# Four-layer GNN kernel: scaled edge weights in PSUM with four step banks, and one-hot tiles built by four single-column compares

## The edit

In the equivariant pass the buffer of scaled weights, `pb`, moves from SBUF to PSUM: each of its two halves takes two of the upper four banks. The steps keep the lower four banks, so a step now waits for the add of the step four before it, not eight. In the two SAGE convolutions the one-hots of a quad are made by four instructions of 128 elements, each with one column of destinations as its operand, in place of one instruction over 512. The equivariant pass keeps the one instruction.

```diff
+def one_hot_by_step(dve, s, onehot, b, half):
+
+    for j in range(4):
+        last = dve.tensor_scalar(onehot[:, 4 * half + j], s["iota"][:], s["dstS"][:, bass.ds(4 * b + j, 1)], None, ALU.is_equal)
+    return last
...
@@ sage, vector (compare, one_hots) and sage_second, vector (one_hots)
-                one_hot(dve, s, onehot, b, b % 2).then_inc(onehot_ready, 1)
+                one_hot_by_step(dve, s, onehot, b, b % 2).then_inc(onehot_ready, 1)
...
@@ equivariant
-        pb = sb("pb", [P, 2, 4, 4, 2, 32])
+        pb = [ps[:, 4 + 2 * k:6 + 2 * k, :].rearrange("p b (v f c w) -> p (b v) f c w", v=2, f=4, c=2) for k in range(2)]
...
-                            last = act.activation(pb[:, r % 2, u, f].rearrange("p c w -> p (c w)"),
+                            last = act.activation(pb[r % 2][:, u, f].rearrange("p c w -> p (c w)"),
...
                     for u in range(4):
-                        pe.wait_ge(added, 4 * q + u + 1)
-                        pe.matmul(ps[:, 4 * r + u, 0:MC], onehot[:, 4 * r + u], msg[:, r, u], start=True,
+                        pe.wait_ge(added, 4 * q + u + 5)
+                        pe.matmul(ps[:, u, 0:MC], onehot[:, 4 * r + u], msg[:, r, u], start=True,
                                   stop=True).then_inc(step_done, 1)
...
-                p4, mm = pb[:, r % 2], msg[:, r % 2]
+                p4, mm = pb[r % 2], msg[:, r % 2]
...
-                dve.tensor_tensor(into, into, ps[:, 4 * (r % 2) + u, 0:MC], ALU.add).then_inc(added, 1)
+                dve.tensor_tensor(into, into, ps[:, u, 0:MC], ALU.add).then_inc(added, 1)
```

More of the change, by code:

```diff
@@ L619, in one_hots @@
                 dve.wait_ge(step_done, 4 * b + 4 + CREDIT - U)
-                one_hot(dve, s, onehot, b, half).then_inc(onehot_ready, 1)
+                one_hot_by_step(dve, s, onehot, b, half).then_inc(onehot_ready, 1)
             def add(k, u, tile):
```

## What the kernel has to compute

```python
# SAGE convolution, twice (128 and 256 features)
msg = jnp.take(h, src, axis=0)
agg = jax.ops.segment_sum(msg, dst, num_segments=n_nodes)
cnt = jax.ops.segment_sum(jnp.ones_like(src), dst, num_segments=n_nodes)
h   = agg / jnp.clip(cnt, 1.0)[:, None] @ Wl + bl + h @ Wr

# equivariant layer, MUL = 32
h = SILU_NORM * silu(edge_scalars @ (W_fc1 / 8.0))
weight = h @ (W_fc2 / 8.0)                  # 128 per edge: wA, wC, wD, wB
g0, g1 = f0[edge_src], f1[edge_src]         # 32 and 32x3 per edge
e0, e1 = edge_attr[:, :1], edge_attr[:, 1:] # 1 and 3 per edge
outA = wA * g0 * e0
outB = wB * jnp.einsum('euk,ek->eu', g1, e1) / SQRT3
outC = (wC * g0)[..., None] * e1[:, None, :]
outD = wD[..., None] * g1 * e0[..., None]
mA, mB, mC, mD = (segment_sum(o, edge_dst) * inv for o in (outA, outB, outC, outD))
```

## Where the time went without the edit

| what | value |
|---|---|
| median of 3 runs | 8600.44 us (8594.31 to 8602.81) |
| the profiled execution's own time | 8578.11 us |
| its span | 8576.2 us |
| TensorE matmul, busy | 3077.7 us (36%) |
| VectorE, busy | 4159.0 us (48%) |
| ScalarE, busy | 1674.6 us (20%) |
| GpSimd, busy | 4805.1 us (56%) |
| mean granted TensorE clock | 0.612 of full speed |

### Profiler output for the unedited kernel

The page is one execution under the profiler, slowest core; times in us unless marked ns, Lnnn a source line. Parts: engine busy times, 40 slices in busy tenths (PEclk is TensorE's granted clock), DMA queues, the critical chain, the costliest instruction groups (busy, mean ns, idle before and its releaser), DMA issues. The chain is left out here.

```text
span 8576.2 us, 87943 instructions
## 1 busy us (share of the span) xinstructions
PE 3077.7 (36%) x14090; PEld 2253.1 (26%) x14090; DVE 4159.0 (48%) x11814; ACT 1674.6 (20%) x5575; POOL 4805.1 (56%) x4952
## 2 busy tenths in 40 slices
PE   7888775666665400000000014655655410000000
PEld 6777674444444200000000012333333300000000
DVE  3333334545433334655657755555555613344466
ACT  0110002111110102222223114555555100000000
POOL 5666663666666445455444425555555167766655
PEclk6666666777877655555555556676677655555555
DMA  3333336655555121111111022323322122222211
GB/s 93 85 86 86 86 85 159 187 172 159 166 167 166 23 53 42 33 39 38 34 36 32 19 52 71 79 78 79 79 75 77 43 64 54 47 49 48 50 41 30
DMA packets 409459, 656.54 MB, mean 77 GB/s; under 512 B 144308, under 2 KB 244854, under 8 KB 408916
## 3 DMA queue, kind: packets, MB, share of 16 engines
q0 software_dynamic: 187184, 437.87, 20.3%
q10 hardware_dynamic: 127152, 159.46, 6.2%
q1 hardware_dynamic: 94836, 55.99, 2.5%
HBM read 555.91 MB, written 97.02 MB: 76 GB/s over the span
## 5 line engine op out<-in xcount | busy, mean ns | idle before, releaser
L1315 POOL DMA_INDIRECT mb_rows<-x_tab,mb_idx x906 | 854.7, 943 | 864.3 <-ACT mb_ps L1364 592.4
L1640 POOL DMA_INDIRECT eq_frow<-f_tab,srcS x880 | 849.5, 965 | 743.4 <-DVE eq_msg L1779 446.5
L810 POOL DMA_INDIRECT s_rows<-y_split,srcS x880 | 865.7, 984 | 569.9 <-issue 223.4
L496 POOL DMA_INDIRECT s_rows<-in_x,srcS x880 | 855.6, 972 | 487.3 <-issue 251.9
L1958 POOL DMA_INDIRECT gt_rows<-h_tab,gt_idx x906 | 879.1, 970 | 431.6 <-issue 281.2
L1702 PE MATMUL eq_ps<-eq_msg,eq_onehot 128*128 128x320 f32 x1760 | 878.1, 671 | 649.9 <-DVE eq_onehot L202 577.2
L1662 ACT ACTIVATE eq_pb<-eq_wrow 128x64 f32<-128x64 f32 (+1 forms) x3520 | 869.2, 334 | 757.2 <-DVE eq_msg L1779 486.8
L1690 PE MATMUL eq_ps<-ident,eq_x 128*128 128x128 f32 x49 | 13.9, 288 | 2098.0 <-DMA eq_m<-in_L_gnn_W_l_D 2098.0
L1702 PEld LDWEIGHTS eq_ps<-eq_msg,eq_onehot 128*128 128x128 f32 x1760 | 492.0, 292 | 1035.9 <-DVE eq_acc L1787 778.8
L990 DVE TENSOR_TENSOR s_agg<-s_agg,s_ps 128x256 f32 x880 | 369.9, 420 | 716.5 <-DMA s_es<-in_side 355.5
L883 PE MATMUL s_ps<-s_onehot,s_rows 128*128 128x128 bf16 x5280 | 514.7, 258 | 496.4 <-issue 249.5
(11 more groups left out here) (432 smaller groups left out, 6167.1 us busy)
## 6 DMA issues: line engine op xcount, KB each, us to landing
eq_wrow<-w_tab ACTq DMA_DIRECT2D x223, 264.0 KB
w_tab<-s_wrow ACTq DMA_DIRECT2D x220, 264.0 KB
s_es<-in_side ACTq DMA_DIRECT2D x220, 136.0 KB
mb_rows<-x_tab,mb_idx POOLq DMA_INDIRECT x906
gt_rows<-h_tab,gt_idx POOLq DMA_INDIRECT x906
s_rows<-in_x,srcS POOLq DMA_INDIRECT x880
s_rows<-y_split,srcS POOLq DMA_INDIRECT x880
eq_frow<-f_tab,srcS POOLq DMA_INDIRECT x880
```

What stands on the lines that cost most here:

```text
L496: pool.indirect_dma_start(rows[:, n % SLOTS, :], None, a["x"], bass.IndirectOffsetOnAxis(ap=s["srcS"][:, n:n + 1], axis=0)).then_inc(gathe ...
L810: pool.indirect_dma_start(rows[:, n % SLOTS, :], None, t["ys"], bass.IndirectOffsetOnAxis(ap=s["srcS"][:, n:n + 1], axis=0)).then_inc(gath ...
L1315: pool.indirect_dma_start(rows[:, r, n, :], None, t["x1"], bass.IndirectOffsetOnAxis(ap=idx[:, r, n:n + 1], axis=0)).then_inc(gathered[r][ ...
L1640: pool.indirect_dma_start(frow[:, n % SLOTS, :], None, t["f"], bass.IndirectOffsetOnAxis(ap=s["srcS"][:, n:n + 1], axis=0)).then_inc(gathe ...
```

## Forecast, written ahead of the run

ScalarE was taken to bound the equivariant pass; shorter scalings, 0.56 us a quad over 220 quads, gave about 120 us, some 100 us likeliest, with step banks hidden and compares counted as nothing: 8500 us, range 8445 to 8625.

## Timing with the edit

Run time went up by 3.7%.

The changed kernel takes 8910.38 us (median of 8 runs, 8892.03 to 8937.09), the kernel before beside it 8597.38 us (8 runs). The ratio is 1.0367, 95% interval 1.0347 to 1.0387: 313 us more. The profiled execution's span is 8907.1 us.

A forecast was written before the change was run, and what follows sets the result against it.

The forecast's parts named there:

- the strongest way to the other side: Scalings keep their pace; four compares delay adds 0.3 us in 440 quads, half on the path: 8665 us; slower 0.20.
- The gap between ScalarE's blocks: Equivariant pass: ScalarE is the limit, 3.93 us of scalings, then 2.7 to 3.1 us in its own queue.
- The shorter scalings: Equivariant pass, ScalarE: 16 scalings into PSUM each about 35 ns shorter, 0.56 us a quad, about 120 us over 220 quads.
- The caveat: ScalarE's scalings: part of the saving may lie in the overlapped tail, or the queue sets the pace and nothing returns.
- The four step banks: Equivariant pass: tying matmuls to the add four steps before gives near 4.5 us, hidden under ScalarE's 6.1 us.
- The four compares: SAGE convolutions, VectorE: one 0.69 us compare becomes four needing 0.5 to 0.9 us together; counted nothing, plus or minus 20 us.

## Review

### Why the prediction was wrong

The forecast was 8500 us (8445 to 8625), a gain of 100 us, with 8665 us as the strongest way to the other side. The change cost 313 us.

**What the loss is.** The equivariant pass grew from 1675.3 to 1937.9 us, and its main cause is that the queues of ScalarE and VectorE pause while GpSimd's gathers run (a register or semaphore instruction of some 50 ns then takes about 700 ns), and that the changed pass meets more of these pauses. With the gathers left out, the pass took 1184.6 us in the kernel before and 1189.9 us in the changed one, both at 4.65 us a quad and without a pause behind the first gathers; with them, the two differ by 263 us. The changed pass alternates between 5 and 10.5 to 12.5 us a quad. Eight gathers in a row, seen twice before and 92 times after, go with it and tear ScalarE's block of scalings apart (idle time inside the blocks 522.3 us, against 42.7 us before, and 3.3 us in the changed kernel without gathers).

**The gap between ScalarE's blocks.** The prediction took ScalarE for the limit, with 3.93 us of scalings a quad and then 2.7 to 3.1 us in its own queue before the next block. That the message follows the end of ScalarE's block was read rightly (0.2 us behind it in the median). The step that failed was to take this sum as fixed work. In the kernel before, the last scaling of a block and the first of the next start 3.07 us apart in the mean, and 1.06 us without gathers: about 2 us of the gap went with the gathers. In the changed kernel the gap shrank to 1.90 us, but a block, from its first start to its last end, grew from 4.14 to 6.49 us (all from the fourth block on), so a quad lost about 1.2 us where it was to gain 0.5. The first sign was at hand: queue instructions with a median of 61 ns and a highest of 720 ns. Here a cost that depends on what another engine does at that moment did not stay put when the change moved the engines against each other.

**The shorter scalings.** The prediction had each scaling shorten by about 35 ns and 120 us come back over the pass. The size was right for the record and wrong for the time. The scalings went from 333 to 302 ns, but 16 of them took 3.93 us before and 3.89 us after where nothing tore them: the starts stayed 0.24 us apart, and only the tail of the last one got shorter. The caveat, that the saving may lie in the overlapped tail, was the true case. The Trainium skill, "ScalarE: Activation LUTs", § Step-by-step: what each stage is for, says that ScalarE writes faster to PSUM than to SBUF; the records agree, the pace of the block does not follow. The Trainium skill, "Perfetto Trace Analysis", § Per-instruction lifecycle: what the profiler-reported window actually captures, says that the reported time of such an instruction runs until its write is acknowledged; a record shorter by 31 ns at unchanged starts fits that.

**The four step banks.** The prediction held that the tie of each matmul to the add four steps earlier stays hidden, near 4.5 us under ScalarE's 6.1 us. For undisturbed engines this was right: without gathers the changed kernel needs 4.65 us a quad. With the gathers, four banks alone cost 28 us (8622.43 us, ratio 1.0034), and in the trace their pass, 1707.2 us, is about as long as in two kernels that leave its code as it was and change only the first layer (1697.9 with the four compares, 1711.2 us with a padded loop). The two equivariant edits together, without the compares, took 8812.89 us, about 218 us more than before. So the forecast failed less by the tie than by leaving out how the pass reacts to pauses. How a pause travels further is read from one stretch and not shown by a run: VectorE's queue loses 3.7 us in front of an add, and with four banks the next matmul, which starts 0.05 us behind that add, depends on it.

**What stays open.** Why the two equivariant edits together cost 218 us and the four banks alone 28 is not settled: the PSUM destination has a part in it, alone or together with the tie. One more queue instruction ahead of each message, in the changed kernel, left it at 8911.66 us; tying the gathers to the start of ScalarE's blocks, by a tie that about five in six quads of the changed kernel already kept, brought it to 8802.82 us, a third of the way back. The PSUM destination with eight step banks wasn't tried, since the steps and the weights together need more than the eight banks there are. What inside the chip pauses the queues isn't shown either, only that it goes with the gathers: leaving them out also takes away the rows they move, and no run separates the two.

**The four compares.** The prediction had them cost nothing, plus or minus 20 us. With the four compares alone the kernel took 8684.43 us, 90 us more; in its trace 65 us of that lie in the first layer, 23 in the untouched equivariant pass. The compares did take what was forecast: four fill 0.88 us in the median, where one of 512 elements took 0.69 us. What was left out is the loop. VectorE runs the first convolution in a loop, whose body grew from 267 to 315 instructions, and from then on VectorE stood idle once per iteration for 2.8 us, 25 times, with fetches of instructions of 8192 bytes rising from 14 to 132 between 200 and 1400 us. The kernel before, with the loop padded to 315 instructions by semaphore increments and its single compare kept, showed the same 70.2 us of gaps and 131 fetches, and started the second convolution at 1525.6 us instead of 1447.4 (1495.5 in the changed kernel); its increments themselves took 48 us of VectorE's queue. So the gaps come from the longer loop. That they make up the 48 us of the changed kernel's first convolution is likely, but no run has four compares without the gaps. VectorE's timeline shows the jump back, at 488.5 us in the kernel before,

```profile
488.45 0.18 DVE L649 COPY s_erow<-s_ps 128x32 f32<-128x32 f32 x1
489.71 0.69 DVE L202 TENSOR_TENSOR s_onehot<-iota,dstS 128x512 f32<-128x512 f32 x1 [1.08 <-PE s_ps L554]
```

and at 502.8 us in the changed kernel, with such a gap:

```profile
502.77 0.18 DVE L656 COPY s_erow<-s_ps 128x32 f32<-128x32 f32 x1
506.78 0.87 DVE L209 TENSOR_SCALAR s_onehot<-iota,dstS 128x128 f32<-128x128 f32 x4 [3.83 <-issue]
```

The Trainium skill, "Runtime: NRT & Kernel Launch", § Instruction fetch mechanics, says that a taken branch to code outside the blocks held in the instruction memory costs a fetch before execution goes on. The fetches that came back with the longer loop agree. That page speaks of blocks of 16 KiB; here the transfers of this queue were of 8192 bytes, and the measurement decides. For the 16 us of the second convolution, which is unrolled, no run separates the longer compares from the rest.

### What to carry to other kernels

Before an idle time marked "issue" is counted as fixed work, look at the durations of the queue's own small instructions: a median of 61 ns with some at 700 ns meant here that something else was in it, and leaving out the suspected partner (here the gathers) gave its price in one run. This pass held two rhythms, and a change that shortened every record of ScalarE's scalings cost it 263 us; judge such a pass by the distribution of its periods, not by a sum of durations. Before a small cost is put down to an edit, look at the same pass in kernels that leave its code as it is: here it came out 23 and 36 us longer in two such kernels. And count the instructions of a loop body before splitting an instruction inside it.

### What the runs showed of the hardware that was not expected

- Register and semaphore instructions of ScalarE's and VectorE's queues, 20 to 60 ns each, took about 700 ns at times while GpSimd's gathers ran: 452 on ScalarE and 15 on VectorE in the equivariant pass before, 643 and 442 in the changed one, and none behind the first gathers when the rest were left out. Beside the gathers of the first convolution VectorE's queue had 374 of them in the kernel before, beside those of the second 4. Without the gathers the equivariant pass of the kernel before took 491 us less (1184.6 against 1675.3 us).
- The changed pass held two rhythms, 6 to 8 us a quad or 5.0 and 10.5 to 12.5 us in turn, and moved from one to the other and back in the middle of a run.
- 48 more instructions in a VectorE loop of 267 brought a gap of 2.8 us in each iteration (25 gaps, 70.2 us), with four compares and with padding alike.
- A ScalarE instruction of 64 elements into PSUM was recorded 31 ns shorter than into SBUF (302 against 333 ns), and a block of 16 lost 0.04 us, not the 0.5 us that 16 such savings would make.
